# A decoder layer in one kernel: attention round reordered, down projection opened with two token blocks

## What was changed

On TensorE the output projection of the first token half is split in two: the first four of its eight chunks of 128 rows (project_begun) run after the query-key projection of pair 3, the other four (project_ended) where the whole stood. The values' projection 0 runs ahead of the query-key projection 1 and no longer behind it; the cross queries run behind the scores of pair 0, the cross output behind the scores of pair 4. On ScalarE and VectorE some steps change places: maxima ahead of the splits, exponentials ahead of the heads' copies, the first norm at the start of the next round, the expert shares (share) later than the choice. The down projection of an expert runs features 0 and 1 of token block 0, then of block 1, before it waits for feature 2.

```diff
--- before.py
+++ after.py
@@ -615,17 +615,29 @@
                 mm.then_inc(pv_mm, 1)
 
 
-            def project(b, t, cross, route):
-                if t == 0:
-                    if isinstance(b, int) and b == 0:
-                        pe.wait_ge(w_split_lo, O1 + 1)
-                    pe.wait_ge(o_lo, count(b, EC, EC))
-                    if route:
-                        pe.wait_ge(rt_exp, count(b - 2, 1, 1))
-                elif cross:
+            def project_part(b, t, chunks):
+                for n, (a, c) in enumerate(PARTS):
+                    for i in chunks:
+                        mm = pe.matmul(ps_wo[t][:, :], o[:, a, i, t * P:(t + 1) * P], wo[:, c, i, :],
+                                       start=(n == 0 and i == 0), stop=(n == 2 and i == EC - 1), skip_group_check=True)
+                return mm
+
+            def project_begun(b, route):
+                if isinstance(b, int) and b == 0:
+                    pe.wait_ge(w_split_lo, O1 + 1)
+                pe.wait_ge(o_lo, count(b, EC, EC // 2))
+                if route:
+                    pe.wait_ge(rt_exp, count(b - 2, 1, 1))
+                project_part(b, 0, range(EC // 2))
+
+            def project_ended(b):
+                pe.wait_ge(o_lo, count(b, EC, EC))
+                project_part(b, 0, range(EC // 2, EC)).then_inc(wo_mm, 1)
+
+            def project(b, cross):
+                if cross:
                     pe.wait_ge(s2_dve, count(b - 1, 2, 1))
-                split_mm(ps_wo[t][:, :], lambda a, i: o[:, a, i, t * P:(t + 1) * P],
-                         lambda c, i: wo[:, c, i, :], EC).then_inc(wo_mm, 1)
+                project_part(b, 1, range(EC)).then_inc(wo_mm, 1)
 
             def ctx_kv(b, route):
                 pe.wait_ge(ct_lo, count(b, 1, 1))
@@ -719,15 +731,15 @@
                 pair(scores, -1)
                 pair(weigh, -4)
                 if head:
+                    values(b, 0)
                     qk_pair(b, 1)
-                    values(b, 0)
                 if route:
                     gate(f, cross)
-                if cross:
-                    cross_q(u, route)
 
                 pair(scores, 0)
                 pair(weigh, -3)
+                if cross:
+                    cross_q(u, route)
                 if head:
                     qk_pair(b, 2)
                     values(b, 1)
@@ -738,6 +750,8 @@
                 pair(weigh, -2)
                 if head:
                     qk_pair(b, 3)
+                if tail:
+                    project_begun(t, route)
                 if route:
                     positions(f, cross)
 
@@ -746,21 +760,21 @@
                 if head:
                     qk_pair(b, 4)
                 if tail:
-                    project(t, 0, cross, route)
+                    project_ended(t)
 
                 pair(scores, 3)
                 if tail:
-                    project(t, 1, cross, route)
+                    project(t, cross)
                 pair(weigh, 0)
                 if cross:
                     cross_weigh(u, route)
                 if head:
                     qk_pair(b, 5)
+
+                pair(scores, 4)
                 if cross:
                     cross_project(u, 0, tail)
                     cross_project(u, 1, tail)
-
-                pair(scores, 4)
                 pair(weigh, 1)
                 if head:
                     values(b, 2)
@@ -793,15 +807,25 @@
 
             def down(e, k):
                 pe.wait_ge(ew_lo_dn, count(e, 1, 1))
-                for c in range(CC):
-                    past(pe, y_done, count(e, CC, c - 3))
-                    for f in range(FC):
-                        if c == 0:
-                            pe.wait_ge(h_lo, count(e, FC, f + 1))
+                def tokens(c, features):
+                    for f in features:
                         for n, (a, w) in enumerate(PARTS):
                             mm = pe.matmul(ps_y[c][:, :], hT[:, a, f, c * P:(c + 1) * P], ew_dn[:, k, w, f, :],
-                                           start=(f == 0 and n == 0), stop=(f == FC - 1 and n == 2))
-                    mm.then_inc(y_mm, 1)
+                                           start=(f == 0 and n == 0), stop=(f == FC - 1 and n == 2),
+                                           skip_group_check=True)
+                    return mm
+
+                past(pe, y_done, count(e, CC, -2))
+                for f in range(FC - 1):
+                    pe.wait_ge(h_lo, count(e, FC, f + 1))
+                    tokens(0, (f,))
+                tokens(1, range(FC - 1))
+                pe.wait_ge(h_lo, count(e, FC, FC))
+                for c in range(2):
+                    tokens(c, (FC - 1,)).then_inc(y_mm, 1)
+                for c in range(2, CC):
+                    past(pe, y_done, count(e, CC, c - 3))
+                    tokens(c, range(FC)).then_inc(y_mm, 1)
 
             def expert(e, k, landed):
                 up_gate(e, k, landed)
@@ -965,10 +989,10 @@
                 pair(heads_out, -5)
                 if route:
                     split_x2(f)
+                if cross:
+                    split_x1(u)
                 if head:
                     qk_out(b, 0)
-                if cross:
-                    split_x1(u)
                 if first:
                     piece_hi(Q1)
                     piece_hi(K1)
@@ -976,19 +1000,19 @@
                 pair(probs_hi, -2)
                 if cross:
                     kv2_hi(u)
+                pair(exps, -1)
                 pair(heads_out, -4)
-                pair(exps, -1)
-                if head:
+                if head:
+                    values_hi(b, 0)
                     qk_out(b, 1)
-                    values_hi(b, 0)
                 if second:
                     piece_hi(O1)
 
                 if cross:
                     q2_high(u)
+                pair(probs_hi, -1)
                 if route:
                     gate_exp(f)
-                pair(probs_hi, -1)
                 pair(heads_out, -3)
                 pair(exps, 0)
                 if head:
@@ -1284,6 +1308,8 @@
                 step(b, 10)
                 vec.tensor_tensor(sel_sum[:, 1, :], sel_sum[:, 0, :], sel[:, 0, :], ALU.add).then_inc(rt, 1)
 
+            def share(b):
+                by_row = lambda ap: ap.unsqueeze(2).to_broadcast([P, TT, NX])
                 vec.tensor_reduce(w_sum[:, :], top_p[:, :, :], AX.X, ALU.add).then_inc(rt, 1)
                 step(b, 12)
                 vec.reciprocal(w_rsum[:, :], w_sum[:, :]).then_inc(rt, 1)
@@ -1373,20 +1399,22 @@
                 first, second = (isinstance(r, int) and r == n for n in range(2))
                 pair = pairs(r, head, tail)
 
+                pair(maxima, -2)
                 if head and not first:
                     split_x(b)
-                pair(maxima, -2)
+                if cross:
+                    norm1(u)
                 pair(probs_lo, -3)
                 if route:
                     split_x2(f)
                 pair(row_scales, -2)
+                pair(maxima, -1)
                 if cross:
                     split_x1(u)
                 if first:
                     piece_lo(Q1)
                     piece_lo(K1)
 
-                pair(maxima, -1)
                 if cross:
                     kv2_lo(u)
                 pair(probs_lo, -2)
@@ -1414,6 +1442,8 @@
                 pair(maxima, 1)
                 if cross:
                     masked(u)
+                if route:
+                    share(f)
                 pair(probs_lo, 0)
                 pair(row_scales, 1)
                 if cross:
@@ -1474,8 +1504,6 @@
                     norm2(u)
                 pair(probs_lo, 4)
                 pair(row_scales, 5)
-                if tail:
-                    norm1(t)
                 if head:
                     values_lo(b, 3)
                 if route:
```

More of the change, by code:

```diff
@@ L721, in work @@
                 if head:
+                    values(b, 0)
                     qk_pair(b, 1)
-                    values(b, 0)
                 if route:
                     gate(f, cross)
+                pair(scores, 0)
+                pair(weigh, -3)
                 if cross:
                     cross_q(u, route)
-                pair(scores, 0)
-                pair(weigh, -3)
                 if head:
```

## What the kernel has to compute

```python
x = layernorm(x + self_attention(x, Wq, bq, Wk, bk, Wv, bv, Wo, bo))      # softmax over 256 keys, 16 heads
x = layernorm(x + cross_attention(ctx, ctx, x, mask, xWv, xWk, xWq, xWo, xbo))   # one head of 64, masked
# experts: probs = softmax(x @ gate.T); top 8 of 32, weights normalised; 512 places per expert
gu = einsum('ech,efh->ecf', buf, gate_up_proj); gate, up = split(gu, 2)
h  = silu(gate) * up                                                      # 384 features
eo = einsum('ecf,ehf->ech', h, down_proj)
x  = layernorm(x + sum over top 8 of (eo of the token * weight))
```

## The kernel as it stood

| | |
|---|---|
| time, median of 3 runs | 2038.67 us (2036.64 to 2045.73) |
| profiled execution | 2036.19 us, span 2034.1 us, mean granted clock 0.952 |
| TensorE (PE) busy | 1793.0 us, 88% |
| VectorE (DVE) busy | 1283.1 us, 63% |
| ScalarE (ACT) busy | 1192.3 us, 59% |
| GpSimd (POOL) busy | 766.5 us, 38% |

### Profiler output for the unedited kernel

One profiled execution on the slowest core, in us unless ns is written; L12 is line 12 of the kernel. 1 busy time (PEld: TensorE's weight loads), 2 busy tenths in 40 slices (PEclk: granted clock), 3 DMA queues, 4 the chain that ended last, 5 costly groups with the idle time before them and its releaser, 6 DMA issues.

```text
span 2034.1 us, 40256 instructions
## 1 busy us (share of the span) xinstructions
PE 1793.0 (88%) x13680; PEld 1034.9 (51%) x13680; DVE 1283.1 (63%) x2553; ACT 1192.3 (59%) x2991; POOL 766.5 (38%) x669
## 2 busy tenths in 40 slices
PE   6899999999999999999997339999999999999990
PEld 4566666666666666566654214444444444444440
DVE  5577788888887888788877634444444444444434
ACT  6888887788777877887785213333333333333324
POOL 1222222223222222222221125556666666655622
PEclk8999999999999999999997559999999999999995
DMA  6654765465546554655457369999999999999939
GB/s 211 138 103 96 148 132 132 90 148 130 130 90 147 127 124 96 145 126 122 104 130 172 104 158 241 239 238 229 226 228 231 226 226 226 240 239 234 192 53 340
DMA packets 609445, 341.37 MB, mean 168 GB/s; under 512 B 505328, under 2 KB 536048, under 8 KB 609392
## 3 DMA queue, kind: packets, MB, share of 16 engines
q1 hardware_dynamic: 580448, 270.42, 56.1%
q0 software_dynamic: 28944, 70.27, 16.4%
HBM read 158.67 MB, written 60.29 MB: 108 GB/s over the span
## 4 chain that ended last, share of the span: by engine, by line
PE 54%; DVE 17%; ACT 15%; issue 9%; DMA 2%; SPq 1%; POOL 1%; DVEq 1%; ACTq 0%; POOLq 0%
PE bank L548 40%; PE bank L802 10%; ACT arena_p L865 4%; DVE stage L1098 3%; ACT stage L883 3%; ACT arena_q L845 3%; DVE s_neg L1128 2%; PE bank L586 2%; PE bank L610 1%; ACT arena_wo L1088 1%; DVE arena_wo L1509 1%; DVE arena_a L1502 1%; ACT arena_a L855 1%; DVE ct L1098 1%; DVE xt L1098 1%
## 5 line engine op out<-in xcount | busy, mean ns | idle before, releaser
L548 PE MATMUL bank<-xt,arena_wo 128*128 128x256 f16 x3072 | 365.1, 276 | 35.1 <-ACT arena_q L845 20.3
L1098 DVE SCALAR_TENSOR_TENSOR arena_wo<-stage,arena_wo 128x3072 f16<-128x3072 f32 (+2 forms) x74 | 181.9, 2462 | 319.6 <-ACT arena_wo L940 304.5
L548 PEld LDWEIGHTS bank<-xt,arena_wo 128*128 128x128 f16 x3072 | 296.7, 99 | 99.5 <-ACT arena_q L845 26.7
L1556 POOL TENSOR_TENSOR arena_q<-arena_q 128x512 f16<-128x512 f32 x128 | 168.6, 1317 | 370.9 <-ACT arena_q L845 354.5
L1638 POOL DMA_INDIRECT acc_rows<-arena_wo,cur_to x128 | 202.6, 1583 | 254.4 <-ACT arena_wo L1072 225.2
L865 ACT ACTIVATE arena_p<-bank,s_neg 128x256 f32<-128x256 f32 x512 | 236.5, 482 | 77.6 <-DVE s_neg L1128 77.5
L802 PE MATMUL bank<-arena_wo 128*128 128x512 f16 x1152 | 259.4, 379 | 21.7 <-DVE arena_wo L1509 21.7
L548 PE MATMUL bank<-arena_v,arena_wo 128*128 128x512 f16 x1152 | 253.5, 381 | 23.8 <-DMA arena_v<-arena_p 23.8
L1560 POOL TENSOR_TENSOR arena_a<-o,arena_a 128x256 f16<-128x256 f32 x128 | 91.2, 712 | 455.8 <-ACT arena_a L855 455.8
L1098 DVE SCALAR_TENSOR_TENSOR stage<-arena_p,s_rden,stage 128x256 f16<-128x256 f32 x512 | 230.8, 510 | 39.8 <-ACT stage L883 39.8
L548 PE MATMUL bank<-arena_q,arena_wo 128*128 128x512 f16 x1152 | 251.3, 379 | 0.0
(11 more groups left out here) (145 smaller groups left out, 2326.1 us busy)
## 6 DMA issues: line engine op xcount, KB each, us to landing
stage<-wguT SPq DMA_DIRECT2D x32, 1536.0 KB
stage<-wdnT SPq DMA_DIRECT2D x32, 768.0 KB
xt<-xT SPq DMA_DIRECT2D x16, 512.0 KB, 4.7
xr<-x_rows SPq DMA_DIRECT2D x16, 512.0 KB, 4.1
stage<-ctxT SPq DMA_DIRECT2D x16, 512.0 KB, 3.8
acc_rows<-x SPq DMA_DIRECT2D x16, 512.0 KB, 3.0
x_rows<-stage SPq DMA_DIRECT2D x32, 256.0 KB, 3.4
arena_wo<-acc_rows SPq DMA_DIRECT2D x8, 1024.0 KB, 10.8
```

The source lines that it names most:

```text
L548: mm = pe.matmul(out_ap, lhs(a, i), rhs(c, i), start=(n == 0 and i == 0), stop=(n == 2 and i == chunks - 1))
L1098: return vec.scalar_tensor_tensor(out=dst, in0=src, scalar=scale, in1=hi, op0=ALU.mult, op1=ALU.subtract)
L1556: gp.tensor_tensor(qk[:, j % 2, 1, :], qk32[:, j % 2, :], qk[:, j % 2, 0, :], ALU.subtract).then_inc(qk_lo, 1)
```

## Timing with the edit

The edit saved 4.1% of the run time.

The changed kernel takes 1954.78 us (median of 4 runs, 1953.22 to 1967.88) against 2041.64 us (median of 4 runs, 2036.64 to 2045.73): ratio 0.959, 95% interval 0.9541 to 0.9639. The profiled execution took 1956.03 us, span 1954.0 us.

What follows compares the result with a forecast made beforehand. The prediction took TensorE to bound the kernel in rounds and experts, so only its idle time could be won. Its terms, 36 us (rounds) + 20 (experts) - 2 (last rounds), gave 54 us less: 1985 us, range 1966 to 2014 us.

Steps and rivals of the forecast that it cites:

- What bounds the kernel: Rounds and experts: TensorE bounds both, busy 187 of 200 us and 486 of 500 us; only its idle time can be won.
- The stands that are filled: Rounds: moved projections fill waits of 1.34 and 1.97 us, 3.31 us in each of 13.4 rounds, 44 us before any discount.
- the 8 us taken off: Rounds: part of the waits returns further on, ScalarE and VectorE being busy 80% and 83%; 36 us counted of 44.
- The stand ahead of the last feature block: Down projection: six more matmuls, 1.46 us, cover a 0.68 us wait per expert, 21.7 us in 32; counted as 20 us.
- The discount for DMA: Experts: 20 us counted of 21.7, since DMA is busy 0.97 of the stage, though TensorE never waits for it there.
- The last rounds: Thin last rounds: the first norm now opens the next round and lengthens them, put at 2 us more.
- The way to the other side: Rounds: later cross steps and norm make scores wait 5 us more in 15 rounds, about 2052 us; chance of slower 0.07.

## Looking back

### Why the prediction gave too little

The change was forecast at 54 us less, 1985 us; it brought 87 us by the medians (2041.64 to 1954.78 us) and 80.1 us by the spans of the two profiled executions.

**The main cause.** TensorE bounds both stages, and the change keeps it from standing idle. In twelve full rounds its idle time fell from 52.2 to 12.7 us, 4.4 to 1.1 us a round; in the experts, whose down projection used to stand 0.68 us each by the rows, it all but stopped standing idle. In the twelve rounds 39.5 us are that idle time and about 10 us are the clock; together they are nearly all of the 50.8 us won there. The experts and the last norm gave another 24.6 us and the thin last rounds 7.2 us; the start lost 2.5 us.

**What bounds the kernel: right.** TensorE was busy 187 of 200 us in the rounds and 486 of 500 us in the experts, and most of what the kernel no longer takes is time in which TensorE stood idle; the rest in the rounds is the clock.

**The stands that are filled: right in place, wrong in the discount.** The prediction counted 3.31 us a round for two named stands (1.34 us ahead of a query-key projection and 1.97 us ahead of the scores of pair 2), 44 us over 900 us, and then took off 8 us, since ScalarE and VectorE are busy 80% and 83% and waits return further on. That step, the 8 us taken off, failed. Idle time fell by 3.3 us a round, the full amount. That the two figures agree so closely is in part luck: the two named stands were 40.2 of the 52.2 us and are gone; most of the other 12 us went too, and of the 12.7 us left 9.2 us lie at a new place, ahead of the cross output. Waits do return with either piece alone, but not with the whole diff. With only the output projection split, TensorE stood 1.64 us ahead of the cross output instead, and the distance from round to round, the period, fell by 0.2 us (2018.92 us against 2040.06 us in all). With only the values moved ahead, it stood 1.55 us ahead of the cross queries, and the period fell by 0.9 us (2018.12 us). The diff puts exactly these two cross steps one step later, and the prediction gave that no price except as a risk. With these two put back in the changed kernel it took 1984.2 instead of 1954.78 us, 29 us more; 26.5 us of this lie in the twelve rounds, and most of the rest in waits for DMA in early experts. The order of maxima, splits, exponentials and first norm on ScalarE and VectorE had no term either; with the old order put back in the changed kernel it took 1979.45 us, 25 us more, with the scores waiting for the exponentials again. The parts are not a sum. The periods are 67.2 us before, 67.0 and 66.3 us with either piece alone, 66.0 us with everything but the cross steps' move, 65.8 us with everything but the new order on ScalarE and VectorE, and 63.7 us with everything.

**The clock: left out of the sum.** Before, TensorE's granted clock fell to its lower level, 1.2 GHz, for 3.4 us seven times between 227 and 1046 us. In the one looked at, the granted clock was 1.00 up to a stand of 2.07 us, the longest of the round, 0.51 in the 3.4 us behind it, and 1.00 again after them. The six of them that lie in full rounds make these rounds 68.7 to 68.9 us long, where the others are 66.9 to 67.3 us, about 1.6 us each. The signs were in the profile before the change: a granted clock of 0.98 to 0.99 in a stage in which TensorE is busy 93% of the time. Eight matmuls of no use put into that stand of the kernel before made it take 2028.28 instead of 2040.06 us, ratio 0.9948 (0.9931 to 0.9964), with none of these stretches left. That kernel moves no useful work, so these 12 us are the clock's. What is not known is why only six of the twelve stands were followed by a fall: they are as long as the others, and behind the longest, 2.10 us, the granted clock stayed at 1.00. The whole diff and the kernel with the split output projection alone, whose longest stands are 0.78 and 1.65 us in these rounds, show no fall there. In the changed kernel TensorE is at 2.4 GHz in all of the twelve full rounds. The Trainium skill, page "TensorE: Matmul & The Clock Gate", section "HAM oscillation — how this bites in real kernels", reckons the price of throttled time as half of it when the clock is at its half rate; by that, 3.4 us cost 1.7 us, and the trace agrees with its 1.6 us.

**The experts: the mechanism right, the size too small.** The stand ahead of the last feature block was taken as 0.68 us in each expert, 21.7 us in all, less a little for DMA. The term was put at 20 us, and the stretch of experts and last norm gave 24.6 us. From expert to expert the time fell from 24.16 to 23.31 us, by 0.85 us, and in one run with only the down projection changed its stage went from 757.5 to 731.1 us. The idle time in a row counts from the modelled end of the last matmul, and each matmul's row reaches about 0.16 us into the next one (0.379 us long, the next 0.216 us behind it). By starts, the six matmuls at 1513.49 us were followed at 1515.63 us, 2.14 us later; at 0.216 us from one matmul to the next they need 1.30 us, so the stand was 0.84 us. The Trainium skill, page "TensorE: Matmul & The Clock Gate", section "Step-by-step: what each phase is for", gives 216 ns from start to start for matmuls of 512 columns; the trace agrees, with 36 matmuls in 7.77 us. The discount for DMA, busy 0.97 of this stage, was hardly needed in the changed kernel: its share went to 1.03, and two early experts took 24.18 and 23.79 us, with 1.0 us of waits. It is not groundless, though: in the kernel with the cross steps put back, TensorE waited 6.2 us for the tokens of early experts, and the stage of the down projections took 738.6 us. Why that one and not the others stays open.

**The last rounds: wrong in sign.** They were put at 2 us more, since the first norm moved to the opening of the next round. They took 7.2 us less (165.5 to 158.3 us), and one of the stretches at the lower clock lay there. With the output projection split alone they took 160.8 us, so most of the gain is likely that move's. With the old order on ScalarE and VectorE, old place of the norm included, they took 157.1 us, so a price of the norm's move does not show beyond 1.2 us. Both are single traces: with only the down projection changed, which leaves the rounds alone, the same stretch took 169.0 us, 3.5 us more than before.

**The way to the other side** (later cross steps and norm delay the other engines, so that the scores wait 5 us more in each of 15 rounds, 2052 us) did not come about; the later cross steps are one of the two moves that make the gain whole. Its sum does not come out either: 15 times 5 us are 75 us more, which less the 20 us of the experts is about 2094 us, and less the whole 54 us about 2060 us. One small wait of its kind exists: the cross output stands 0.77 us in each round for VectorE, 9.2 us between 200 and 1000 us.

### What to carry to other kernels

Where one engine bounds a loop and stands in a few places, a piece of work put into one stand may only move the stand to the next step whose operand another engine has not finished. Go through the loop from there to the end of the round and see whether that step is moved as well. Here the two stands of 1.34 and 1.97 us gave 0.9 and 0.2 us a round by themselves, and 3.5 us together with the moves that kept them from coming back. Read a granted clock under 1.00 in a busy stage as a price of its own, look at what the engine did before each fall, and take stands between streams of matmuls from start to start rather than from the idle time in the row.

### What was not expected of the hardware

- The clock fell to 1.2 GHz for 3.4 us in six of twelve rounds, right behind the stand ahead of the scores of pair 2 (2.07 us in the one looked at), though TensorE was busy 187 of 200 us in that stage. In the other six, with stands of 1.69 to 2.10 us, it did not fall.
- Eight matmuls that compute nothing of use, 1.89 us in each of some 14 rounds, made the kernel before 12 us faster.
- DMA engines busy a share of 0.97 to 1.03 did not hold TensorE back in the experts, at 229 and then 240 GB/s, except for some early ones: 1.0 us of waits in the changed kernel, 6.2 us in the kernel with the cross steps put back.
